# A causal attention block with a gated residual: 64-row projections and transposes, a table of PSUM banks, orders by engine, moved biases, and masks multiplied first

### Which function is being tuned?

```python
def reference(L0_attn_x, L0_attn_Wqkv, L0_attn_bqkv, L0_attn_Wo, L0_attn_bo, L0_ffn_factors, L0_ffn_bias):
    ...   # B, T, C, H, HD = 4, 512, 256, 16, 16
    def attn(x, Wqkv, bqkv, Wo, bo):
        qkv = x @ Wqkv.T + bqkv
        q, k, v = jnp.split(qkv, 3, axis=-1)
        q, k, v = (to_heads(q), to_heads(k), to_heads(v))
        q = _rope(q)
        k = _rope(k)
        att = jnp.einsum('bhqd,bhkd->bhqk', q, k) * scale
        att = jnp.where(causal, att, -jnp.inf)
        att = jax.nn.softmax(att, axis=-1)
        y = jnp.einsum('bhqk,bhkd->bhqd', att, v)
        return y.transpose(0, 2, 1, 3).reshape(b, t, c) @ Wo.T + bo
    def ffn(x, factors, bias):          # factors: 8 x 256 x 256
        mixed = jnp.einsum('btd,rde->bte', x, factors)
        return mixed / math.sqrt(8) + bias
    xn = _layernorm(x, axis=-1)
    return x + attn(xn, ...) * _silu(ffn(xn, ...))
```

### Which lines change?

Projections contract 64 rows at a time: two output tiles are worked on side by side, one in each half of the array's rows, first with one half of the contraction (`begin_qk`, `begin_vg`, `begin_o`), then with the other (`project_*`, odd numbers). Transposes of x, y, o and of the maxima are cut into 64-row tiles that go to two banks. Value products, the first sequence's x and the last sequence's y and output keep 128 rows. Each engine gets a list of steps of its own, and a table names the bank of each output; pairs of chunks always have two neighbouring banks. The causal masks are multiplied first (`start=True`), and the products are added to them. The q/k bias is added on ACT for all units but the first, followed by two wide products on DVE (`by_cos`) and POOL; the v bias goes through the output weights once (`bias_o`) instead of being added to the values of each sequence. The factors' first half is loaded ahead of the q/k weights and summed ahead of the transposes; the warm-up matmuls fall from 24 and 5 to 13 and 2. Joined pairs of groups (`+` in the list) are 19.

```diff
-WARM_UP = 24
-KEEP_WARM = 5
+WARM_UP = 13
+KEEP_WARM = 2
...
+    "tensor": """
+    sum_factors 0 0, turn_x 0 0-1, keep_warm 0 0, begin_qk 0 0, project_qk 0 1, begin_qk 0 2, sum_factors 0 1,
+    project_qk 0 3, begin_vg 0 0, begin_vg 0 2, project_vg 0 1, project_vg 0 3, turn_x 1 0, maxima 0 0,
...
+    maxima 0 18, begin_qk 1 2, scores 0 0 + maxima 0 20, shift 0 0, project_qk 1 3, maxima 0 22-24, bias_o 0 0,
...
+BY_SCALAR = tuple((b, u) for b in range(B) for u in range(UNITS) if (b, u) != (0, 0))
+TURNED = ("turn_x", "turn_y")
+ON_TWO_BANKS = ("first_shift", "shift", "turn_o", "end_turn_o")
...
+def in_halves(kind, b):
+
+
+    return kind in BEGUN and (kind != "project_o" or b < B - 1)
+
+
+def turned_by_side(kind, b):
+
+
+    return kind in TURNED and (kind, b) not in (("turn_x", 0), ("turn_y", B - 1))
...
-JOINED = (("maxima", 0, 18), ("maxima", 0, 32), ("maxima", 1, 20), ("maxima", 1, 32), ("maxima", 1, 36),
-          ("maxima", 2, 10), ("maxima", 2, 12), ("maxima", 2, 14), ("maxima", 2, 18), ("maxima", 2, 30),
-          ("maxima", 3, 0), ("maxima", 3, 8), ("maxima", 3, 14), ("maxima", 3, 24), ("scores", 0, 6),
-          ("scores", 0, 14), ("scores", 0, 16), ("scores", 0, 20), ("scores", 0, 26), ("scores", 0, 30),
-          ("scores", 0, 38), ("scores", 1, 0), ("scores", 1, 4), ("scores", 1, 10), ("scores", 1, 18),
-          ("scores", 1, 38), ("scores", 2, 0), ("scores", 2, 4), ("scores", 2, 14), ("scores", 2, 26),
-          ("scores", 2, 30), ("scores", 2, 34), ("scores", 3, 0), ("scores", 3, 4), ("scores", 3, 8),
-          ("scores", 3, 16), ("scores", 3, 20), ("scores", 3, 30),)
...
+        def half_products(pe, banks, turn, operands):
+
+
+
+            last = []
+            for n, at in enumerate(operands):
+                last = []
+                for which, (bank, (lhs, rhs, columns)) in enumerate(zip(banks, at)):
+                    rows = side(which + turn)
+                    last.append(pe.matmul(bank[:, columns], lhs[rows], rhs[rows], start=(turn == 0 and n == 0),
+                                          stop=(turn == 1 and n == len(operands) - 1)))
+            return last
...
+        def turn_tiles(pe, banks, tiles, column):
+
+
+            for tile, at in zip(tiles, column):
+                for n, bank in enumerate(banks):
+                    mm = pe.transpose(bank[0:math.prod(tile.shape[1:]), at * ROWS:(at + 1) * ROWS], tile[side(n)],
+                                      ident[side(n), side(n)])
+            return mm
...
+        def qk_operands(b, i, order):
+
+            return [[(wqk_sb[:, a, k, n * P:(n + 1) * P], xnT[:, m, k, :], slice(0, T)) for n in (i, i + 1)]
+                    for k, (a, m) in order]
...
-                             start=False, stop=(half == 1))
-
-        def maxima_products(pe, step):
+                             start=(half == 0), stop=(half == 1))
...
+                    mm = pe.matmul(ps[:, col:col + (tile + 1) * P],
+                                   qk[b % 2][0][rows, h // SIDES, tile * P:(tile + 1) * P],
+                                   qk[b % 2][1][rows, h // SIDES, 0:(tile + 1) * P], start=False, skip_group_check=True,
+                                   stop=(n == len(blocks[0]) - 1))
+            return mm
...
+                elif kind == "begin_qk":
+                    wait_two_banks(pe, ("project_qk", b, i))
+                    if b == 0:
                         pe.wait_ge(s_split, count("split", 0, i // 2))
                     pe.wait_ge(taken["turn_x"], count("turn_x", b, KC - 1))
-                    for n, (k, (a, m)) in enumerate(products):
-                        mm = pe.matmul(ps[:, :], wqk_sb[:, a, k, i * P:(i + 1) * P], xnT[:, m, k, :],
-                                       start=(n == 0), stop=(n == len(products) - 1))
-                    mm.then_inc(done_pe[kind], 1)
+                    first_turn_done(pe, half_products(pe, both_banks(("project_qk", b, i)), 0,
+                                                      qk_operands(b, i, products)), ("project_qk", b, i))
+                elif kind == "project_qk" and i % 2:
+                    pe.wait_ge(s_halves, halved_at[(kind, b, i - 1)])
+                    for mm in half_products(pe, both_banks((kind, b, i - 1)), 1, qk_operands(b, i - 1, products)):
+                        mm.then_inc(done_pe[kind], 1)
...
+                    both = banks_of[kind](pe, step)
+                    mask_of[kind](pe, both)
                     if step in joined:
                         second = joined[step]
-                        both_second = {"maxima": maxima_products, "scores": score_products}[second[0]](pe, second)
-                    mask_of[kind](pe, both).then_inc(done_pe[kind], 2)
+                        both_second = banks_of[second[0]](pe, second)
+                        mask_of[second[0]](pe, both_second)
+                    products_of[kind](pe, step, both).then_inc(done_pe[kind], 2)
                     if step in joined:
-                        mask_of[second[0]](pe, both_second).then_inc(done_pe[second[0]], 2)
+                        products_of[second[0]](pe, second, both_second).then_inc(done_pe[second[0]], 2)
...
+                    eng.tensor_tensor(by_sin[:], biased[i], sin_t[:].unsqueeze(1).broadcast_to([P, 2, T]), ALU.mult
+                                      ).then_inc(s_by_sin, 1)
...
+                elif kind == "by_cos":
+                    dve.wait_ge(*qk_taken(b, 2 * i + 1))
+                    dve.tensor_tensor(rotated[i], biased[i], cos_t[:].unsqueeze(1).broadcast_to([P, 2, T]), ALU.mult
+                                      ).then_inc(s_by_cos, 1)
...
+                    act.activation(biased[i // 2][:, i % 2, :], ps[:, :], ACT.Identity, bias=bqk_sb[:, i:i + 1], scale=1.0
+                                   ).then_inc(s_biased, 1)
...
-                    for h in range(2):
-                        heads = slice(h * H // 2, (h + 1) * H // 2)
-                        bias_v = bias_sb[:, 0:C].rearrange("p (h d) -> p h d", h=H)[:, heads]
-                        v = vaug[:, b % 2, :, heads, 0:HD]
-                        last = pool.tensor_tensor(v, v, bias_v.unsqueeze(1).broadcast_to([P, QT, H // 2, HD]), ALU.add)
-                    last.then_inc(s_values, 1)
-                    bias_g = bias_sb[:, C:2 * C].unsqueeze(1).broadcast_to([P, QT, C])
+                    bias_g = bias_sb[:, 0:C].unsqueeze(1).broadcast_to([P, QT, C])
```

More of the change, by code:

```diff
@@ L193 @@
[L193 to L198, removed]
@@ L206, in plan @@
[L206 to L218, removed]
@@ new lines, in in_halves, with steps_of @@
+def in_halves(kind, b):
+    return kind in BEGUN and (kind != "project_o" or b < B - 1)
+def turned_by_side(kind, b):
+    return kind in TURNED and (kind, b) not in (("turn_x", 0), ("turn_y", B - 1))
+def steps_of(text):
+    order, joined = [], {}
+    for entry in text.split(","):
+        both = entry.split("+")
+        for word in both:
+            kind, b, numbers = word.split()
+            first, _, last = numbers.partition("-")
+            by = 2 if kind == "maxima" or kind == "scores" and len(both) == 2 else 1
+            order += [(kind, int(b), i) for i in range(int(first), int(last or first) + 1, by)]
+        if len(both) == 2:
+            joined[order[-2]] = order[-1]
+    return order, joined
@@ new lines, with banks_for @@
+RING_KINDS = ("turn_x", "bias_o", "sum_factors", "project_qk", "project_vg", "maxima", "first_shift", "shift",
+              "scores", "values", "turn_o", "turn_y", "project_o", "end_values", "end_turn_o", "end_turn_y")
+PAIRED = ("maxima", "scores")
+def banks_for(step):
+    kind, b, i = step
+    if kind in BEGUN.values():
+        (of,) = (name for name in BEGUN if BEGUN[name] == kind)
+        return [(of, b, n) for n in range(i, i + (2 if in_halves(of, b) else 1))]
+    if kind in ON_TWO_BANKS:
+        return [step, step + (1,)]
+    if turned_by_side(kind, b) or kind in PAIRED:
+        return [(kind, b, i), (kind, b, i + 1)]
+    return [step] if kind in RING_KINDS and kind not in BEGUN and step != ("end_values", B - 1, 2) else []
@@ new lines, in block_kernel @@
+def block_kernel(nc, x, wqk, bqk, wv, wo, factors, bias_rows, cos, sin, bv, out):
+    orders = {engine: steps_of(text)[0] for engine, text in ORDERS.items()}
+    joined = steps_of(ORDERS["tensor"])[1]
+    orders["tensor"] = [step for step in orders["tensor"] if step[0] not in PAIRED or step[2] % 2 == 0]
+    pairs_done = set(joined.values())
+    named = {step for order in orders.values() for step in order}
+    named |= {(kind, b, i + 1) for kind, b, i in orders["tensor"] if kind in PAIRED}
+    nth = {}
+    for step in sorted(named):
+        nth[step] = 1 + sum(other[0] == step[0] for other in nth)
+    projected = sorted(step[1:] for step in named if step[0] == "project_qk")
+    bank_of, before_in_bank, held = {}, {}, {}
+    firsts = iter("".join(FIRST_BANKS))
+    for step in orders["tensor"]:
```

(165 more changed lines are left out.)

426 lines of the change are left out of this document (237 added, 189 removed).

### What did one profiled run look like?

The page is one execution under the profiler, slowest core; times in us unless marked ns, Lnnn a source line. Parts: engine busy times, 40 slices in busy tenths (PEclk is TensorE's granted clock), DMA queues, the critical chain, the costliest instruction groups (busy, mean ns, idle before and its releaser), DMA issues.

```text
span 221.5 us, 5568 instructions
## 1 busy us (share of the span) xinstructions
PE 209.9 (95%) x2193; PEld 141.4 (64%) x2193; DVE 165.8 (75%) x271; ACT 137.1 (62%) x268; POOL 112.8 (51%) x104
## 2 busy tenths in 40 slices
PE   6999998988999999999999999999999999999992
PEld 2478866656657556676875576658757565585571
DVE  7469659969999896976995779769965996832053
ACT  2242280295766584985447996992269568969940
POOL 7783969793480610450679500442770029249902
PEclk9999999999999999999999999999999999999997
DMA  5995815216100440161045400026145000002002
GB/s 174 350 357 187 191 65 198 73 57 202 37 0 9 154 133 1 37 205 53 4 143 186 156 3 6 3 76 205 60 153 182 0 9 3 3 9 95 3 0 95
DMA packets 15789, 21.46 MB, mean 97 GB/s; under 512 B 2068, under 2 KB 9236, under 8 KB 15764
## 3 DMA queue, kind: packets, MB, share of 16 engines
q1 hardware_dynamic: 15248, 20.06, 27.4%
q0 software_dynamic: 192, 0.52, 1.0%
q10 hardware_dynamic: 324, 0.52, 0.7%
HBM read 6.16 MB, written 2.10 MB: 37 GB/s over the span
## 4 chain that ended last, share of the span: by engine, by line
PE 70%; DVE 19%; POOL 3%; issue 3%; ACT 2%; DMA 1%; ACTq 0%; DVEq 0%; POOLq 0%
PE ring_ps L482 15%; DVE rowmax L830 12%; PE ring_ps L548 10%; PE ring_ps L519 9%; PE ring_ps L605 8%; PE ring_ps L624 6%; PE ring_ps L492 5%; PE ring_ps L500 5%; PE ring_ps L568 4%; PE ring_ps L674 3%; PE ring_ps L640 2%; DVE rowmax L837 2%; PE ring_ps L679 1%; DMA stack_k<-parts 1%; DVE by_sin L805 1%
## 5 line engine op out<-in xcount | busy, mean ns | idle before, releaser
L830 DVE TENSOR_REDUCE rowmax<-ring_ps 128x2 f32<-128x768 f32 (+3 forms) x100 | 85.7, 906 | 16.2 <-PE ring_ps L500 15.8
L942 ACT ACTIVATE probs<-ring_ps 128x512 f32<-128x512 f32 x160 | 83.6, 611 | 22.3 <-PE ring_ps L500 11.1
L519 PE MATMUL ring_ps<-stack_k,stack_q 62*128 62x512 f32 (+3 forms) x256 | 37.0, 354 | 2.6 <-DVE rowmax L830 1.5
L482 PE MATMUL ring_ps<-probs,vaug 128*17 128x256 f32 (+3 forms) x528 | 37.8, 426 | 0.0
L548 PE MATMUL ring_ps<-stack_q,stack_k 64*128 64x128 f32 (+3 forms) x256 | 36.3, 353 | 0.8 <-DVE rowmax L830 0.4
L500 PE MATMUL ring_ps<-ident_bf,masks 64*128 64x128 bf16 (+1 forms) x640 | 36.4, 210 | 0.0
L712 POOL TENSOR_TENSOR parts<-parts 128x1024 fp32r<-128x1024 f32 x7 | 16.7, 2382 | 26.8 <-ACT parts L913 26.8
L519 PEld LDWEIGHTS ring_ps<-stack_k,stack_q 62*128 62x128 f32 x256 | 20.9, 186 | 12.1 <-issue 5.5
L482 PEld LDWEIGHTS ring_ps<-probs,vaug 128*17 128x17 f32 x528 | 13.9, 97 | 20.8 <-issue 15.8
L548 PEld LDWEIGHTS ring_ps<-stack_q,stack_k 64*128 64x128 f32 x256 | 20.7, 186 | 8.1 <-issue 5.7
L624 PE MATMUL ring_ps<-wvg_sb,xnT 128*128 128x512 f32 x96 | 25.1, 405 | 0.0
(11 more groups left out here) (95 smaller groups left out, 279.3 us busy)
## 6 DMA issues: line engine op xcount, KB each, us to landing
stack_q<-parts SPq DMA_DIRECT2D x48, 128.0 KB, 2.6
stack_k<-parts SPq DMA_DIRECT2D x42, 128.0 KB, 2.6
probs<-factors SPq DMA_DIRECT2D x2, 1024.0 KB, 9.0
out<-result SPq DMA_DIRECT2D x8, 256.0 KB, 2.1
xbuf<-x SPq DMA_DIRECT2D x3, 512.0 KB, 8.3
xbuf<-x SPq DMA_DIRECT2D x2, 256.0 KB, 2.9
probs<-wqk SPq DMA_DIRECT2D x2, 256.0 KB, 4.4
stack_k<-parts POOLq DMA_DIRECT2D x4, 128.0 KB, 3.6
```

Source lines behind the costliest of these rows:

```text
L482: mm = pe.matmul(ps[32 * s:32 * s + HD + 1, first:end], vaug[:, b % 2, j, h, :], probs[:, slot, col + first - j * P:col + end - j * P], st ...
L519: pe.matmul(ps[:, col:col + (tile + 1) * P], qk[b % 2][0][rows, h // SIDES, tile * P:(tile + 1) * P], qk[b % 2][1][rows, h // SIDES, 0:(ti ...
L830: taking = dve.tensor_reduce(of_both, keys, AX_X, ALU.max)
L942: act.activation(probs[:, chunk % PROB_SLOTS, :], ps[:, :], ACT.Exp, scale=float(HD) ** -0.5).then_inc(taken[kind], 1)
```

### How fast was the old version?

| | before |
|---|---|
| time, median of 3 runs (range) | 222.69 us (222.26 to 223.56) |
| profiled execution: span from first to last instruction | 221.5 us (no time of its own is listed beside it) |
| PE busy | 209.9 us (95%), 2193 matmuls |
| PE weight loads busy | 141.4 us |
| DVE busy | 165.8 us (75%) |
| ACT busy | 137.1 us (62%) |
| POOL busy | 112.8 us (51%) |
| chain that ended last | PE 70%, DVE 19%, POOL 3%, issue 3%, ACT 2% |
| mean granted PE clock | 0.994 |

### What happened to the run time?

Run time went up by 2.0%.

| | before | after |
|---|---|---|
| time, median of 4 runs (range) | 222.47 us (222.15 to 223.56) | 227.69 us (225.57 to 230.78) |
| ratio after to before, 95% interval | | 1.0201 (1.0143 to 1.0258) |
| profiled execution: its time; span | none listed; 221.5 us | 230.78 us; 229.0 us |
| PE busy; idle in the span | 209.9 us; 11.6 us | 203.8 us; 25.2 us |

The kernel became 2.0% slower, about 4.5 us. The profiled execution of after was its longest, with a mean granted clock of 0.960 against 0.983 and 0.984 in its other runs, so its times behind 30 us are read for kinds of waits and not for sums.

What follows compares the result with a forecast made beforehand. TensorE was taken to bound the kernel in the middle; 222.7 us, less 9 for fewer turns between 128-row and 64-row work, less 2.5 for warm-up, plus 2 for lost joined pairs, gave 213.2 us. Predicted 213 us, range 205 to 221.

Steps and rivals of the forecast that it cites:

- Fourteen fewer of both kinds free 4.7 us ... so I count 2.5 us: At the start: fewer warm-up products free 4.7 us, but first maxima also wait for the rotary chain; 2.5 us saved.
- what counts there is TensorE time, and work moved between VectorE, ScalarE and GpSimd is nearly free: Middle of the kernel, 100 to 150 us: TensorE bounds it, busy 49.54 of 50 us; VectorE has 38.71, ScalarE 36.85.
- fewer turns between 64-row and 128-row work: Between attention groups: about 45 stretches become 64-row work, each saving 0.20 us of entering and leaving, 9 us in all.
- lost pairs: Attention groups: joined pairs fall from up to 38 to 19, each lost one costing about 0.1 us, 2 us.
- The price of a turn: Attention groups: entering 64-row work costs 0.10 us (0.34 against 0.24 us a pair); leaving taken as equal, an estimate.
- gain nothing: Projections themselves: a 128-row product takes 0.247 us, two 64-row halves side by side about 0.24 us, so no saving.
- The strongest way to a slower kernel: Projections: 64-row halves or doubled weight loads don't overlap, adding 22 us, near 236 us; slower by over 0.5% had 0.09.
- no gain: Attention groups: masks first merely reverse the alternation of bf16 and fp32 groups, so they save nothing.

### Why was the prediction wrong?

The forecast was 213 us, 4% faster; the kernel became 2.0% slower (ratio 1.0201, 1.0143 to 1.0258).

**The main cause of the slower time is the start.** The change loads the first half of the factors ahead of the q/k weights, sums it ahead of the first transposes of x, and has 13 and 2 warm-up products instead of 24 and 5. In the trace PE then idles for 3.05 us until the factors land, and the granted clock falls to 0.50 (1.2 GHz), where 16 factor products take 6.74 us. The first q/k product comes at 17.73 us instead of 12.23 us. With the loads, the sums and the warm-up of the kernel before put back, and all else of the change kept, the ratio was 1.0051 (1.0018 to 1.0083), 224.29 us, so the start costs 1.5 of the 2.0 points (0.8 to 2.2 by the two intervals), about 3.3 us. With the warm-up alone put back the products took 3.62 us and the ratio was 1.0123 (1.0067 to 1.0178). That interval overlaps the change's own, so the shares of the clock and of the order are open. The Trainium skill, "TensorE: Matmul & The Clock Gate", Part 1, says that the lower clock is the default and activity releases it; the fall behind 3.05 idle us agrees.

**The step that failed first** was "Fourteen fewer of both kinds free 4.7 us ... so I count 2.5 us". The warm-up products were counted as PE work that could simply go. They covered a wait, and what the change put in their place, the factor sum, was neither there in time nor allowed anything of the chain (transpose, q/k product, rotary step) to pass it. The move of the factors' load and sum stood in the diff and was given no term at all. Instead of a gain of 2.5 us the start measured a loss of about 3.3 us. That is 5.8 of the 14 us between the forecast (9.5 us faster) and the result (4.5 us slower).

**The step that failed next, and by more,** was "what counts there is TensorE time, and work moved between VectorE, ScalarE and GpSimd is nearly free". By it, everything but the start was to save 7 us (9 for fewer turns between 64-row and 128-row work, less 2 for lost pairs); with the old start put back the kernel was still about 1.1 us slower than before, a miss of about 8 us. The step was read off the kernel before, where PE idled for only 2.20 us between 60 and 190 us, and it stopped holding once PE had less to do. With the old start put back, PE was busy for 202.2 us instead of 209.9, yet idle for 21.2 us of the span instead of 11.6. So the saved time became idle time.

Part of it is PE waiting for ACT and DVE to read its output banks. When half of the exponentials and half of the maxima's reading were left out of both kernels, the changed one with the old start fell from a ratio of 1.0051 to 0.9555 and the kernel before only from 1 to 0.9691, so about 4.2 us of the lost gain hang on how long ACT and DVE read; the changed kernel was then 2.9 us the faster. That it is the wait for a free bank, and not for the results, is argued from the trace, where PE waited 4.1 us for exponentials and 1.3 us for maxima before it could write the next masks. "Trainium Kernel Development and Optimization" in the Trainium skill, section Best Practices, says that tiling TensorE speeds up its work but not the emptying of PSUM; these runs agree.

The rest of the slower time goes with TensorE's clock. In the trace with the old start the granted clock was 0.53 for 3.5 us behind a stretch of such waits, and the five runs with a mean clock of 0.994 or more took 223.15 to 223.84 us, within the range of the kernel before on that chip (222.56 to 223.85); the other five took 224.73 to 226.77 us. That the waits set the lower clock off wasn't tried by itself. Of the idle time 5.00 us are left between 60 and 190 us when the reading is halved, and their cause stays open: order of the steps, stacked rows and transposes all show small waits. No run shows whether the two-bank outputs of the transposes or the bank table cause them.

**What held, in part by luck.** The saving of PE time had about the size that was forecast, 7 us. In the timelines PE's stretches of 128-row work fall from 62 in the kernel before to 21 in the changed one, 41 fewer where about 45 were counted, and PE's busy time fell by 7.7 us between the kernel before and the changed one with the same start, and by 11.8 us (205.7 to 193.9) between the two with half of the reading left out. These busy times are rough: in the kernel before, halving the reading alone took 4.2 us off, with the same 2193 matmuls.

The price of a turn, 0.10 us to enter 64-row work and 0.10 to leave it, was misread. It set 0.34 us behind 128-row work against 0.24 us for a group right behind other products; in the same trace a group behind 64-row masks takes 0.33 us, so entering costs about 0.01. The cost lies elsewhere: four masks take 0.21 us ahead of a 128-row projection instead of 0.10, and six 128-row products between attention groups took 1.59 us, where twelve 64-row halves took 1.44, though the projections were to "gain nothing". That these 0.27 us a stretch (0.01, 0.11 and 0.15, read at projections alone) lie near the 0.20 us assumed is luck. The Trainium skill's "TensorEngine Tiling (Array Packing)", Key Properties, says that a change of tiling mode drains TensorE; the 0.11 us more that the masks take ahead of a projection agree.

The strongest way to a slower kernel, halves that don't overlap, did not happen: twelve 64-row halves took 1.44 us, 0.240 us a pair.

**Masks first were called "no gain".** They don't explain the loss: with the masks put behind the products again the ratio was 1.0162 (1.0100 to 1.0224), not told apart from the change. But in the kernel before, masks first alone gave 0.9928 (0.9902 to 0.9954), about 1.6 us. There PE is what counts: the 56 stretches of 64-row work between 26 and 200 us took 68.5 us instead of 71.2, two groups between a projection and the values 0.80 us instead of 0.85.

### What carries over to other kernels?

Before a filler on the busiest engine is cut, look at what it covers: a wait for data that follows it, and the clock behind that wait. A busy share of 99% says that an engine's time counts now, not that it will after a saving of 4%; check beside each saving how fast the others empty what the engine fills. A price read from two rows of a trace holds only if the same kind of work stands ahead of both. Price every line of the diff that moves a load or a step ahead of the first work of the chain, even where the change is about something else.

### What was not expected of the hardware?

The 3.05 us without a matmul were followed by a window of 3.35 us at a clock of 0.50, in which products of 128x256 elements ran at half speed (16 took 6.74 us; with the gap filled 3.62 us). Short waits did the same later on: with the old start put back, 2.90 us of which PE was busy for 1.64 were followed by 3.50 us at a clock of 0.53. And the order of a short bf16 product and a longer float32 product in the same bank was worth 0.7% of a kernel that is bound by TensorE, although the instructions and their number were the same.
